# In the half scans: added tiles one scan later, smaller pieces of the first half's tail, gates read from PSUM, and the second half's gates made inside the scan with Tanh

### What is the reference?

```python
xz = x @ W_in.T
xr, z = jnp.split(xz, 2, axis=-1)
...
def step(h, inp):
    dt_t, b_t, c_t, x_t = inp
    a_bar = jnp.exp(dt_t[:, :, None] * a_diag)
    h = a_bar * h + (dt_t * x_t)[:, :, None] * b_t[:, None, :]
    y = jnp.einsum('bds,bs->bd', h, c_t) + D * x_t
    return (h, y)
_, ys = jax.lax.scan(step, h0, (...))
y = ys.transpose(1, 0, 2)
return y * jax.nn.silu(z) @ W_out.T
```

### What does the change do?

The tiles are turned in the order 0, 1, 3, 2, and DVE adds tile 0 of a round behind the second scan of the next round instead of the first. The first half's gates, turns, projections and expansion have new places, and a projection and an expansion are issued in two pieces each. The gate of tile 0 reads the last sum from PSUM. The z of half 1 is computed by PE at rounds 2.5 to 11.5 and copied by ACT; ACT takes its Tanh(z/2) at rounds 29.0 to 30.5 and DVE multiplies (1 + tanh) by z behind the scans, with the factor 0.5 in the gate. The rows of B for the first two rounds are fetched once half 0's row is stored. The gelus of half 0 come two by two behind each turned gate of half 1.

```diff
-    ORDER = [(q, j) for q in range(ROUNDS) for j in range(NT // NH)]
+    TURNS = (0, 1, 3, 2)
+    ORDER = [(q, j) for q in range(ROUNDS) for j in TURNS]
     ADDED, SUMMED, POOLED = ([qj for qj in ORDER if way(*qj) == name] for name in ("added", "summed", "pooled"))
     TO_SCALE = [qj for qj in ORDER if way(*qj) != "added"]
     MIXED = ((0, 3), (1, 3))
-    TILE_ORDER = (3, 1, 2, 0, 4, 5, 6, 7)
-    AT_YG = (18.0, 18.4, 18.8, 19.8)
-    AT_YT, AT_OUT = (18.9, 19.7, 20.5, 21.3), (19.4, 20.2, 21.0, 21.8)
-    AT_LN, AT_UP, UP_STEP = 22.5, 24.9, 0.8
+    TILE_ORDER = (0, 1, 3, 2, 4, 5, 6, 7)
+    AT_Z, Z_BANK, AT_BENT = (2.5, 5.5, 8.5, 11.5), 3, (29.0, 29.5, 30.0, 30.5)
+    AT_YG = (17.5, 18.2, 18.9)
+    AT_YT, AT_OUT = (17.8, 18.5, 19.3, 20.1), (18.9, 19.7, 20.5, 21.3)
+    AT_LN, AT_UP, UP_STEP = 22.4, 24.7, 0.8
...
+        def gated_tile(k):
+
+            return y_s[:, TILE_ORDER[k]] if k % TH == 0 else yg[k % 2]
...
+            def row_of_b(q):
+
+                h, s = divmod(q, S)
+                bb_in[q % BRING].step(sp.dma_start(bb[q % BRING], b_d[s:s + 1, half_cols(h)].rearrange(
+                    "a t -> (a t)").partition_broadcast(P)))
+
             for h in range(NH):
                 wait(x_rows_ready[h], 1)
                 b_out[h].step(sp.dma_start(b_d[:, half_cols(h)], x_rows[R:R + S, half_cols(h)]))
+                if h == 0:
+                    wait(b_out[0], 1)
+                    for q in range(BRING - 1):
+                        row_of_b(q)
             wait(w_con_ready, FT // 2)
-            for q in range(ROUNDS):
-                h, s = divmod(q, S)
-                if s == 0:
-                    wait(b_out[h], 1)
+            for q in range(BRING - 1, ROUNDS):
+                if q == S:
+                    wait(b_out[1], 1)
                 if q >= BRING:
                     wait(u_ready, 2 * (q - BRING) + 2)
-                bb_in[q % BRING].step(sp.dma_start(bb[q % BRING], b_d[s:s + 1, half_cols(h)].rearrange(
-                    "a t -> (a t)").partition_broadcast(P)))
+                row_of_b(q)
...
-                    if h and d >= DTL - 1:
+                    if h and d == DTL - 1:
                         wait(z_kept, TH)
-                        for i in range(2 * (d - DTL + 1), 2 * (d - DTL + 2)):
+                        for i in range(TH):
                             z_ready.step(A(z_tiles[i], z_tiles[i], ACT.Silu))
+                if h:
+                    A(table[:, 0:1], a_neg[:, 0:1], ACT.Softplus).then_inc(ev("table_set"), 1)
...
+            def gates_of_scan():
+
+                for i in range(TH):
+                    yield AT_Z[i] + 0.9
+                    keep_z(TH + i)
+                for i in range(TH):
+                    yield AT_BENT[i]
+                    if i == 0:
+                        wait(yg_ready, TH)
+                    z_bent.step(A(y_s[:, i], z_tiles[TH + i], ACT.Tanh, scale=0.5))
...
                     if s == 0:
                         wait(dt_ready[h], d + 1)
                     a_ready.step(A(whole(A_BANKS[n % 2]), dt_t[:, d, half_cols(h)], ACT.Exp, scale=a_neg[:, s:s + 1]))
-                    if q == 0:
-                        keep_z(TH + d)
                     if d == 0 and q >= 2:
-                        scale_states(q - 2, 3)
+                        scale_states(q - 2, 2)
                     if d >= 2 and q:
-                        scale_states(q - 1, d - 1)
+                        scale_states(q - 1, TURNS[d - 1])
                     advance(parts, (n - 1) / DTL)
             advance(parts, DONE - 1)
-            scale_states(ROUNDS - 2, 3)
-            for j in range(1, TH):
+            scale_states(ROUNDS - 2, 2)
+            for j in TURNS:
                 scale_states(ROUNDS - 1, j)
-            wait(z_kept, NT)
-
-
-            for k in range(TH, NT + 2):
-                if k < NT:
-                    z_ready.step(A(z_tiles[k], z_tiles[k], ACT.Silu))
-                if k >= TH + 2:
-                    turned_gated(k - 2)
-            for f in range(FT):
-                wait(f_kept, f + 1)
-                f_ready.step(A(gl[0][f], gl[0][f], ACT.Gelu))
+
+            for k in range(TH, NT):
+                turned_gated(k)
+                for f in range(2 * (k - TH), 2 * (k - TH) + 2):
+                    wait(f_kept, f + 1)
+                    f_ready.step(A(gl[0][f], gl[0][f], ACT.Gelu))
...
             def add_y(q, j):
 
                 n, i = ADDED.index((q, j)), q // S * TH + j
-                wait(h_T, q * TH + j + 1)
-                if n and (q - 1, j) in ADDED or (q - 2, j) in ADDED:
+                wait(h_T, ORDER.index((q, j)) + 1)
+                if n:
                     wait(y_added, n)
-                y_added.step(V.scalar_tensor_tensor(out=y_s[:, i], in0=whole(TURN_BANKS[j % 2]),
+                last = j == 0 and q % S == S - 1
+                turned = whole(TURN_BANKS[j % 2])
+                y_added.step(V.scalar_tensor_tensor(out=turned if last else y_s[:, i], in0=turned,
                                                     scalar=c_t[:, i, q % S:q % S + 1], in1=y_s[:, i],
                                                     op0=ALU.mult, op1=ALU.add))
+                if last:
+                    wait(y_added, n + 1)
...
+            def bend_z(i):
+
+                wait(z_bent, i - TH + 1)
+                own_(V.scalar_tensor_tensor(out=z_tiles[i], in0=y_s[:, i - TH], scalar=1.0, in1=z_tiles[i],
+                                            op0=ALU.add, op1=ALU.mult))
...
-                y = whole(SUM_BANKS[h][j]) if j in SUM_BANKS[h] else y_s[:, i]
-                yg_ready.step(V.tensor_tensor(yg[k % 2], y, z_tiles[i], ALU.mult))
+                y = whole(TURN_BANKS[0] if j == 0 else SUM_BANKS[h][j]) if j == 0 or j in SUM_BANKS[h] else y_s[:, i]
+                yg_ready.step(V.scalar_tensor_tensor(out=gated_tile(k), in0=y, scalar=0.5 if h else 1.0,
+                                                     in1=z_tiles[i], op0=ALU.mult, op1=ALU.mult))
...
-                    if q and d == 0:
+                    if q and d == 1:
                         add_y(q - 1, 0)
+                        if q == S:
+                            gate(0)
...
-            for j in (0, 3):
-                add_y(ROUNDS - 1, j)
-
-            for k in range(TH, NT + 2):
+
+            bend_z(TH)
+            add_y(ROUNDS - 1, 0)
+            gate(TH)
+            bend_z(TH + 1)
+            add_y(ROUNDS - 1, 3)
+            for k in range(TH + 1, NT + 2):
                 if k < NT:
                     gate(k)
+                if k < NT - 1:
+                    bend_z(k + 1)
...
-            for i in range(TH, NT):
-                gate_of_x(i)
...
+                    if k < TH and d == 1:
+                        yield
...
-            def steps_of_scan():
+            def gates_of_scan():
+
+                for i in range(TH):
+                    yield AT_Z[i]
+                    if i == 0:
+                        wait(d_read[1], TH)
+                    wait(z_kept, TH + i)
+                    for k in range(CT):
+                        at = (TH + i) * P
+                        last = mm(whole(Z_BANK), hT[:, k, at:at + P], w_in1[:, k, DI:2 * DI],
+                                  start=(k == 0), stop=(k == CT - 1))
+                        if k == 0:
+                            yield AT_Z[i] + 0.5
+                    z_psum.step(last)
+
+            def turns_of_scan():
 
                 for k in range(TH):
                     yield AT_YT[k]
                     turn_gated(k)
+
+            def steps_of_scan():
+
+                for k in range(TH):
                     yield AT_OUT[k]
-                    output(k)
+                    for _ in output(k):
+                        yield AT_OUT[k] + 0.25
                 yield AT_LN + 1.4
                 norm_half(3, 0)
                 for f in range(FT):
                     yield AT_UP + UP_STEP * f
-                    up(0, f)
-
-            parts = due([steps_of_scan()])
+                    for _ in up(0, f):
+                        yield AT_UP + UP_STEP * f + 0.4
+
+            parts = due([gates_of_scan(), turns_of_scan(), steps_of_scan()])
...
-                for j in range(TH):
-                    n = q * TH + j
-                    if n < 2:
+                for n, j in enumerate(TURNS):
+                    if q or n >= 2:
+                        turned_used(*((q, j - 2) if j >= 2 else (q - 1, j + 2)))
...
```

More of the change, by code:

```diff
@@ L241, in adaln_kernel @@
         carry = sb("carry", [P, S, DTL])
+        table = sb("table", [P, 2])
         path = cos[:, :].rearrange("p (f i) -> p f i", f=FT)
@@ L450, in adaln_kernel @@
         z_kept = count("z_kept", NT)
-        z_ready = count("z_ready", NT)
+        z_ready = count("z_ready", TH)
+        z_bent = count("z_bent", TH)
         yg_ready = count("yg_ready", NT)
@@ L981, in keep_z @@
                 wait(z_psum, i + 1)
```

(82 more changed lines are left out.)

2 lines of the change are left out of this document (1 added, 1 removed).

### What does the profiler show before the change?

How to read it: one execution, slowest core, us unless ns; L and a number is a source line. 1 busy time by engine, 2 the same in 40 slices (tenths; PEclk the granted TensorE clock), 3 DMA queues, 4 the chain that set the end, 5 groups by cost and what they waited for, 6 DMA issues and landing times.

```text
span 607.5 us, 9761 instructions; the slowest of 8 cores (590.6 to 607.5 us)
## 1 busy us (share of the span) xinstructions
PE 520.4 (86%) x3814; PEld 334.8 (55%) x3814; DVE 407.2 (67%) x651; ACT 319.0 (53%) x465; POOL 300.5 (49%) x245
## 2 busy tenths in 40 slices
PE   2999898989899999997997787878777678977997
PEld 2956766555556776663443354444444445545846
DVE  3346496989997334357657679999999779963101
ACT  0323012343335768745557468888765587865030
POOL 1000232999997011102103679999996799911100
PEclk9999697999999999998999779999999899989999
DMA  8953565300000000000001111111121011000010
GB/s 229 257 203 116 208 215 168 76 5 2 3 1 4 4 1 3 2 1 0 4 0 54 35 36 52 54 50 50 40 53 35 18 52 36 1 0 1 0 36 35
DMA packets 22195, 32.47 MB, mean 53 GB/s; under 512 B 4515, under 2 KB 13219, under 8 KB 22147
## 3 DMA queue, kind: packets, MB, share of 16 engines
q1 hardware_dynamic: 20918, 30.73, 17.1%
q10 hardware_dynamic: 1232, 1.12, 0.5%
HBM read 24.25 MB, written 1.21 MB: 42 GB/s over the span
## 4 chain that ended last, share of the span: by engine, by line
PE 52%; DVE 18%; issue 10%; POOL 9%; ACT 6%; DMA 3%; SPq 2%; DVEq 0%; ACTq 0%; POOLq 0%
POOL arena L817 7%; DVE slots L1280 6%; PE PS L1730 6%; DVE arena L1498 5%; PE PS L2012 5%; PE PS L1686 5%; PE PS L1699 4%; PE PS L1997 4%; PE PS L1593 3%; PE PS L1543 3%; PE PS L2039 3%; PE PS L1863 2%; DMA arena<-in_WqT 2%; PE PS L1815 2%; PE PS L1935 2%
## 5 line engine op out<-in xcount | busy, mean ns | idle before, releaser
L817 POOL TENSOR_TENSOR arena<-arena 128x1024 f32<-128x1024 f32 x44 | 104.9, 2398 | 36.8 <-DMA arena<-b_d 28.1
L1001 ACT ACTIVATE arena<-PS 128x1024 f32<-128x1024 f32 x72 | 73.6, 1024 | 71.3 <-PE PS L1699 54.6
L1280 DVE TENSOR_REDUCE slots<-PS 128x1 f32<-128x512 f32 (+3 forms) x152 | 93.0, 658 | 19.7 <-PE PS L1689 17.9
L1056 ACT ACTIVATE PS<-arena,a_neg 128x512 f32<-128x512 f32 x128 | 87.7, 688 | 32.7 <-DVE arena L1498 32.4
L2039 PEld LDWEIGHTS PS<-ident,arena 128*128 128x128 f32 x512 | 60.4, 145 | 76.0 <-DVE arena L1498 37.5
L2039 PE MATMUL PS<-ident,arena 128*128 128x128 f32 x512 | 75.7, 284 | 30.2 <-DVE arena L1498 25.7
L1498 DVE TENSOR_TENSOR_SCAN arena<-PS,carry,arena 128x512 f32<-128x512 f32 x64 | 78.3, 1265 | 3.3 <-ACT PS L1056 3.3
L1498 DVE TENSOR_TENSOR_SCAN arena<-PS,arena 128x512 f32<-128x512 f32 x64 | 73.4, 1203 | 7.5 <-ACT PS L1056 7.5
L1686 PE MATMUL PS<-arena 96*128 96x512 bf16 (+3 forms) x192 | 59.5, 347 | 6.7 <-DVE n_pieces L1295 2.3
L1699 PE MATMUL PS<-arena 99*128 99x128 bf16 x576 | 55.8, 220 | 0.0
L1730 PE MATMUL PS<-arena 128*32 128x128 f32 x1152 | 51.2, 281 | 0.0
(11 more groups left out here) (241 smaller groups left out, 959.8 us busy)
## 6 DMA issues: line engine op xcount, KB each, us to landing
arena<-b_d SPq DMA_DIRECT2D x22, 256.0 KB, 3.2
arena<-arena SPq DMA_DIRECT2D x22, 192.0 KB
cos<-b_d SPq DMA_DIRECT2D x10, 256.0 KB, 3.3
arena<-arena SPq DMA_DIRECT2D x22, 64.0 KB
z_first<-in_x SPq DMA_DIRECT2D x2, 512.0 KB, 7.9
arena<-in_WqT SPq DMA_DIRECT2D x1, 1024.0 KB, 11.4
arena<-in_WkT SPq DMA_DIRECT2D x1, 1024.0 KB, 14.7
w_in<-in_WvT SPq DMA_DIRECT2D x1, 1024.0 KB, 15.1
```

Source lines behind the costliest of these rows:

```text
L817: u_ready.step(pool.tensor_tensor(u_r[u % UPAIRS], dtx[:, 2 * p:2 * p + 2, half_cols(h)], bb[q % BRING].unsqueeze(1).broadcast_to([P, 2, H ...
L1001: ins = A(pT[g % P_RING], PS[:, 2 * (g % 2):2 * (g % 2) + 2, :].rearrange("p a n -> p (a n)"), ACT.Exp, scale=SCALE)
L1056: a_ready.step(A(whole(A_BANKS[n % 2]), dt_t[:, d, half_cols(h)], ACT.Exp, scale=a_neg[:, s:s + 1]))
L1280: smax_read.step(V.tensor_reduce(slots[:, h * NT + q:(h + heads - 1) * NT + q + 1:NT, a // HALF:a // HALF + 1], parts, AX_X, ALU.max))
```

### How long did it take before?

| | |
|---|---|
| time, median of 3 runs | 613.76 us |
| the profiled execution's own time | 609.48 us |
| span of its slowest core (core 4) | 607.5 us |
| spans of the 8 cores | 590.6 to 607.5 us |
| mean granted TensorE clock, core 4 | 0.960 |
| PE busy | 520.4 us (86%) |
| DVE busy | 407.2 us (67%) |
| ACT busy | 319.0 us (53%) |
| POOL busy | 300.5 us (49%) |

### What was predicted before the run?

DVE was taken to set the pace in the even stretch (49 scans fill 55.83 of 63 us) and to wait outside it; the change targets those waits. 6 + 6 + 4 - 2 = 14 us saved, giving 600 us, range 587 to 612.

### Did it help?

New time over old: 0.972, so faster.

The changed kernel took 589.01 us, the median of 4 runs (588.92 to 592.41 us), against 612.17 us for the kernel before in the runs beside it (602.46 to 622.76 us). By that comparison the changed kernel's ratio to the kernel before is 0.972, with a 95% interval of 0.967 to 0.977; the two medians alone divide to 0.962. The profiled execution's own time is 588.93 us and its slowest core's span 586.9 us.

What follows compares the result with a forecast made beforehand.

Steps and rivals of the forecast that it cites:

- Opening, 6 us: Before and in the first scans: spreading half 1's z over later rounds and fetching B earlier saves 6 us.
- Middle, 6 us: Middle rounds: adding one scan later and smaller PE pieces remove about 6 us of DVE's waits for turned tiles and decays.
- Close, 4 us: After the scans: silu's table load and silus leave the path, half 0's gelus come earlier; saves 4 us.
- New work, 2 us: Four DVE multiplications by (1 + tanh) and fuller PE and ACT queues in rounds 2 to 12 cost about 2 us.
- The other side: Tanhs between Exps need eight 1.28 us table loads, holding decays 10 us; z pieces delay turns, eating the rest: 618 us.

### Why was the prediction right in its time, and not in its mechanism?

The forecast was 600 us (587 to 612), 14 us faster, as 6 for the opening, 6 for the middle and 4 for the close, less 2 for new work. Measured were 589.0 us, at the fast edge of that range, and a ratio of 0.972. That the time fell into the range is in part luck: the largest savings came from two meetings of VectorE (DVE) and GpSimd (POOL) that the prediction did not name.

**The main cause.** Twice a DVE operation with both operands in SBUF met POOL at work there, and the change took both meetings away; they weigh about the same. One is an operand's place. Before, the gate of half 0's tile 0 read two operands in SBUF and took 5.76 us on every core, against 0.67 us for a gate with one operand in PSUM, because POOL was in the middle of a gapless run of operations. With that operand alone put back into SBUF, rounds 16 to 19 took 31.3 us instead of 24.7, and the kernel 598.7 us, a ratio of 0.985 to the kernel before instead of 0.972. On the two cores of that run where DVE got in ahead of POOL's next product, the same gate took 0.87 and 0.88 us and the stage 25.8 us. The other stands in the opening: on three of the eight cores two products of dt and x took 5.34 us instead of 1.4 us. PE sat idle behind them for 4.8 us instead of 1.2, then had half its clock for 13.7 us, and the time from the last softplus to round 4 was 34.6 to 34.7 us there, against 25.9 us on the two cores whose clock stayed up; the metric is the slowest core. With only the early rows of B in the kernel before, it took 598.0 us against 609.6 us, a ratio of 0.986, and the slowest core's span lay 5 us above the fastest's instead of 17.

**Opening, 6 us: the size held on the slow cores, the cause was wrong.** The step said that half 1's z stood in the way of the first turns. With z alone put back ahead of the scans, the changed kernel took 591.7 us, a ratio of 0.973 against 0.972: rounds 0 to 3 are 0.9 us longer and rounds 4 to 15 are 1.0 us shorter. The 9.43 us that the step read for z on core 4 were 7.13 us on core 1. Core 4's followed 4.82 us of idle time, which the collision had made, and ran at first at a granted clock of 0.51. The step also took one core's row for all: core 0 had none of this and went from 25.9 us (last softplus to round 4) to 26.6 us. What did help was the early B, which the step named, though for another reason than a shorter wait for the DMA: POOL is done before DVE begins. The shorter wait alone gave nothing: in the kernel before with only B's rows early, the one core whose clock stayed up began its first scan 2.3 us earlier than core 0 before and reached round 4 after the same 25.9 us.

**Middle, 6 us: the size was right, by luck; the cause was wrong.** The step read DVE's waits, 10.7 us for turned tiles and 10.8 us for decays, and expected the later addition and the smaller pieces to take them away. Rounds 16 to 19 got 6.2 us shorter in the median, but 5.1 us of that is one instruction's busy time, which no list of waits shows, and the gate's operand accounts for 6.6 us. The waits mostly changed hands: on core 1 those for turned tiles fell from 10.6 to 0.4 us and those for decays rose from 5.9 to 15.8 us. With the addition alone moved back, rounds 16 to 19 took only 0.2 us more. Rounds 4 to 15 took 65.2 us instead of 62.5, and the whole from the last softplus to the end 5.9 us more, so the addition does earn its place; but in rounds 4 to 15 it does so only by paying for z, since with z ahead of the scans they took 61.4 us with the early addition and 61.5 us with the late one. What the smaller pieces gave by themselves was not tried; rounds 20 to 27, where they lie, went from 56.0 to 56.6 us.

**Close, 4 us: right where the clock did not change.** The stage from the last scan to the contraction fell from 20.7 to 16.3 us in the median, and the rest behind it from 48.5 to 46.9 us, 6.0 us in all. On core 0 they had been 20.2 and 46.8 us, so there the close gained 3.8 us. Core 1, with 21.3 and 48.5 us before, gained 6.6 us; from 546 to 555 us its granted clock was 0.87, and core 0's 1.00. The step had no term for that. With the gelus alone moved back behind all gated turns, the two stretches took 18.8 and 48.3 us, 3.9 us more, a lower clock (0.94) included. With silus and gelus both moved back they took 23.6 and 46.8 us, 7.2 us more, but there an addition also waits for a silu. So a share of the silus alone is not shown.

**New work, 2 us: too small.** Rounds 4 to 15 are 1.1 us longer, rounds 24 to 27 0.8 us and rounds 28 to 31 1.7 us, 3.6 us in all. With z back ahead of the scans the first of these is 1.0 us shorter, and without the Tanhs the last is 0.5 us shorter. The other 2 us have no run of their own.

**The other side.** The strongest case against was eight table loads of 1.28 us around the Tanhs. No load stands near them: the four Tanhs took 0.61 to 0.64 us each among Exps. The page "ScalarE: Activation LUTs" of the Trainium skill, section "Table sets: the hidden batching unit", lists exp and tanh in one set, and this trace agrees.

**A row that would have told it.** The gate's 5.76 us stood in the trace of before as the one instruction of its line eight times as long as its neighbours. The page "SBUF — State Buffer" of the Trainium skill, section "Who interferes with whom", says that a VectorE instruction with two inputs in SBUF contends with a GpSimd one that reads SBUF; section "SBUF: two separate sides" of the same page says that whichever of the two starts first keeps the shared ports for its whole instruction. With the gate's operand back in SBUF the traces agree on who blocks: it took 0.88 us where DVE got in ahead of POOL's next product, and 6.13 us where POOL's product had begun. They also agree on how long in the opening, where each product of DVE waited for one of POOL's. At the gate the measurement goes further than one instruction, since DVE stayed blocked over three POOL operations of 2.35, 2.33 and 1.25 us.

### What carries over to other kernels?

Look through the longest single instances of each VectorE line, not only through waits and means: an instruction with both operands in SBUF beside a busy GpSimd shows its lost time as busy time. Put one of its operands into PSUM, or give GpSimd its work so early that it is done. With the slowest of eight cores as the metric, compare a fast and a slow core of the same execution stage by stage first; here a collision that some cores missed by a microsecond was worth as much as one that all of them had. Read the granted clock beside the stages too: what followed the collision in the opening was in part a clock at half its level.

### What did the hardware show that was not expected?

- How long DVE stayed blocked differed from place to place, and no run shows why. At the gate it did not get in between POOL's operations. On core 0, with the gate in SBUF, it started 0.29 us behind POOL's, took 6.13 us, and ended 0.56 us after the third of POOL's gapless operations; before, it took 5.76 us in the same way. In the opening before, on cores 3, 4 and 5, it did get in: two products took 2.59 and 2.82 us on core 4, each ended about 0.55 us after one POOL product, and POOL's next product took 2.79 instead of 2.35 us. Where DVE began just ahead of POOL's next product, it took 0.88 us and POOL 2.80 instead of 2.35 us.
- Taking work off PE ahead of a stage is not free: with z gone, PE idled for 6.41 us in the first round, the granted clock was 0.51 in the 10 us behind it, and eight turns took 1.94 us instead of 1.06. In the close, a gap for the gelus brought the clock from 1.00 to 0.94 in the next 9 us.
